# The second layer's projection with VectorE's step in another order

## The diff under test

In the cosine projection VectorE's step takes `subtract_high` first, ahead of the normalisation, instead of between `to_unit` and `sum_squares`. Every instruction, its sequence and its semaphores stay as they are, and so do the orders on the other engines and in the other kinds of projection.

```diff
             def step(j, u):
+                if cosine:
+                    run(subtract_high, j, u, -LAG)
                 run(normalize, j, u, XN)
                 if cosine:
                     run(to_unit, j, u, -1)
@@
                 if queries:
                     run(keep_latent, j, u, 0)
-                run(subtract_high, j, u, -LAG)
+                if not cosine:
+                    run(subtract_high, j, u, -LAG)
                 if plain or keys:
                     run(take_v, j, u, 0)
                 if cosine:
```

## What the kernel has to compute

```python
def rms_norm(x, scale):
    d = x.shape[-1]
    norm = jnp.linalg.norm(x, ord=2, axis=-1, keepdims=True)
    rms = norm * d ** (-0.5)
    return scale * (x / (rms + EPS))
B, N, C = x.shape
H = 16
hd = C // H
scale = hd ** (-0.5)
qkv = (x @ Wqkv).reshape(B, N, 3, H, hd)
qkv = jnp.transpose(qkv, (2, 0, 3, 1, 4))
q, k, v = (qkv[0], qkv[1], qkv[2])
q = rms_norm(q, q_scale)
k = rms_norm(k, k_scale)
attn = jnp.einsum('bhnc,bhmc->bhnm', q, k) * scale
...
x = x + _L1_attn_ref(_layernorm(x, axis=-1), L1_attn_Wqkv, L1_attn_Wproj, L1_attn_bproj, L1_attn_q_scale, L1_attn_k_scale)
```

## Where the time went without the edit

| what | value |
| --- | --- |
| time, median of three runs | 2339.08 us (2338.49 to 2341.52) |
| the profiled execution's own time | 2336.71 us |
| span of that execution | 2334.7 us |
| VectorE busy over the whole span | 1594.4 us (68%) |
| ScalarE busy over the whole span | 1323.7 us (57%) |
| TensorE matmuls busy over the whole span | 1692.6 us (72%) |
| GpSimd busy over the whole span | 790.7 us (34%) |
| first sum of squares to last, VectorE (31 steps) | 1482.7 to 1614.9 us |

### Profiler output for the unedited kernel

How to read it: one execution, slowest core, us unless ns; L and a number is a source line. 1 busy time by engine, 2 the same in 40 slices (tenths; PEclk the granted TensorE clock), 3 DMA queues, 4 the chain that set the end, 5 groups by cost and what they waited for, 6 DMA issues and landing times. The chain is left out here.

```text
span 2334.7 us, 58035 instructions
## 1 busy us (share of the span) xinstructions
PE 1692.6 (72%) x18220; PEld 1098.5 (47%) x18220; DVE 1594.4 (68%) x3058; ACT 1323.7 (57%) x2431; POOL 790.7 (34%) x1492
## 2 busy tenths in 40 slices
PE   3669999985554788888651697464799999751997
PEld 2424444444433455555451586232344444351886
DVE  7769999978966677777541132897799999652332
ACT  3658888882332676676510243476688888720443
POOL 4411111113444555555447254122111111055344
PEclk9779999998966899999955799787799999955999
DMA  5643333321224222222112565334332232142441
GB/s 164 211 95 106 112 102 111 105 77 48 68 93 140 71 77 81 78 77 80 33 53 102 184 228 177 104 126 127 82 81 80 81 80 78 32 138 86 125 119 53
DMA packets 254089, 237.29 MB, mean 102 GB/s; under 512 B 82307, under 2 KB 221663, under 8 KB 253968
## 3 DMA queue, kind: packets, MB, share of 16 engines
q1 hardware_dynamic: 242640, 210.73, 31.4%
q0 software_dynamic: 11328, 25.04, 3.1%
HBM read 142.13 MB, written 94.73 MB: 101 GB/s over the span
## 5 line engine op out<-in xcount | busy, mean ns | idle before, releaser
L1018 DVE TENSOR_REDUCE plain_neg<-plain_max 128x4 f32<-128x1024 f32 x512 | 607.3, 1219 | 91.0 <-PE plain_max L808 88.6
L1135 ACT ACTIVATE plain_prob<-plain_exp 128x1024 f32<-128x1024 f32 x512 | 510.0, 1022 | 55.8 <-PE plain_exp L897 49.6
L1018 DVE TENSOR_REDUCE causal_neg<-causal_max 128x6 f32<-128x768 f32 x256 | 238.8, 954 | 96.3 <-PE causal_max L815 95.0
L910 PE MATMUL plain_exp<-plain_prob,plain_vst 128*9 128x256 f32 x4096 | 271.6, 383 | 30.6 <-ACT plain_prob L1135 30.3
L1090 POOL TENSOR_TENSOR plain_msp<-plain_neg,plain_nil 128x16 bf16<-128x16 f32 x128 | 28.2, 220 | 679.7 <-DVE plain_neg L1018 679.7
L808 PE MATMUL plain_max<-kept_kst,kept_qst 48*128 48x256 bf16 x2048 | 193.6, 279 | 88.9 <-DVE plain_neg L1018 49.2
L1135 ACT ACTIVATE causal_prob<-causal_exp 128x768 f32<-128x768 f32 x256 | 196.9, 809 | 69.3 <-PE causal_exp L897 67.1
L897 PE MATMUL plain_exp<-kept_qst,kept_kst 50*128 50x256 bf16 x2048 | 200.8, 274 | 5.6 <-DMA kept_qst<-plain_mrow 4.2
L1099 POOL TENSOR_SCALAR_AFFINE_SELECT causal_prob<-causal_prob 128x512 f32<-128x512 f32 x256 | 162.3, 634 | 0.0
L910 PEld LDWEIGHTS plain_exp<-plain_prob,plain_vst 128*9 128x9 f32 x4096 | 87.5, 90 | 145.2 <-ACT plain_prob L1135 64.4
L808 PEld LDWEIGHTS plain_max<-kept_kst,kept_qst 48*128 48x128 bf16 x2048 | 77.3, 95 | 147.8 <-DVE plain_neg L1018 76.8
(11 more groups left out here) (306 smaller groups left out, 3708.5 us busy)
## 6 DMA issues: line engine op xcount, KB each, us to landing
kept_qst<-qk_stacks SPq DMA_DIRECT2D x192, 96.0 KB
kept_kst<-qk_stacks SPq DMA_DIRECT2D x192, 96.0 KB
e_wx<-w_experts SPq DMA_DIRECT2D x35, 514.5 KB
qk_stacks<-plain_parts SPq DMA_DIRECT2D x32, 384.0 KB, 2.6
kept_qst<-qk_stacks SPq DMA_DIRECT2D x192, 64.0 KB
kept_kst<-qk_stacks SPq DMA_DIRECT2D x192, 64.0 KB
qk_stacks<-cosine_parts SPq DMA_DIRECT2D x32, 384.0 KB, 2.6
slots<-plain_empty SPq DMA_DIRECT2D x16, 645.0 KB, 3.3
```

What stands on the lines that cost most here:

```text
L910: i = nc.tensor.matmul(place[32 * g:32 * g + VW, q0:T], vst[:, k, kt, h, :], prob[:, h // 2, h % 2, T * kt:T * kt + T - q0], start=kt == 0 ...
L1018: nc.vector.tensor_reduce(neg[:, k % 2, :, :, p].rearrange("p t x -> p x t"), scores, AX.X, ALU.max, negate=True).then_inc(s_read, 1)
L1135: nc.scalar.activation(prob[:, p, :, 0:SW], exp_ring[EXP_AT[p]][:, :, 0:SW], ACT.Exp, scale=SCALE)\
```

## Measured

The kernel now needs 1.4% more time.

The changed kernel takes 2374.10 us (median of three runs, 2371.29 to 2374.98) against 2339.08 us before: a ratio of 1.0144, 95% interval 1.0121 to 1.0167, or 35.0 us more. The profiled execution's span grew from 2334.7 to 2372.3 us.

What follows compares the result with a forecast made beforehand. The prediction took VectorE to bound the projection: a 1.83 us wait less 0.79 us of relief adds 1.04 us a step, 29 us over 28 steps, plus about 2 us at the end, giving 2370 us, between 2361 and 2385.

Steps and rivals of the forecast that it cites:

- VectorE bounds the projection: Cosine projection, steady stretch: VectorE is the limiting engine, busy 97.6 of 100 us, with 4.31 us per step.
- A wait of 1.83 us in each step: VectorE, ahead of the rest: idle until ScalarE's high part ends, 1.78 us, or an estimated 1.83 with the semaphore, every step.
- the 0.05 us that the prediction added for the semaphore: Between ScalarE's high part and VectorE's rest: the semaphore raises the wait from 1.78 to an estimated 1.83 us.
- The wait comes from the root at the head of ScalarE's step: ScalarE makes the high part of b-2 only after the root of b-1, which waits for VectorE's sums; 1.78 us idle.
- The normalisation gets back 0.79 us: VectorE's two normalising instructions no longer run beside GpSimd's low part, and fall from 1.38 to 0.59 us each step.
- A step of 5.35 us, 28 times 1.04 us, and 2 us for the end: VectorE's step grows by 1.04 us to about 5.35 us; 28 steps make 29 us, the last steps about 2 us.
- TensorE's and ScalarE's work still fits into the step: In the cosine projection, TensorE's and ScalarE's work of one step fits into the longer step of 5.35 us.
- The way to the faster side: At VectorE's rest: high part ready, no wait, only the relief of 28 times 0.79, or 22 us, giving 2317 us; no chance stated.

## Afterwards

### Why the prediction was right, and which reason in it was wrong

The main cause of the 35.0 us: with the rest (`subtract_high`) first in its step, VectorE waits for ScalarE's high part of the same sequence, the bf16 copy that the rest subtracts: 58.2 us in all, some 1.8 us in each step. When the rest was given the data of the sequence before, which lay ready, and no other instruction was changed, that idle time fell to 1.7 us and the kernel took 2336.05 us beside 2337.02 for the kernel before (ratio 0.9993, 0.9983 to 1.0002). The relief that comes with the new order, a shorter normalisation, is real, and it is smaller than the wait: 56.1 us more idle time against 21.1 us less normalisation.

Point by point:

- *VectorE bounds the projection, so idle time put into its step is paid in full.* Right. VectorE was busy 97.6 of 100 us in the steady stretch before, and 65.4 after. Of the 35.0 us, 34.7 lie between the first sums and the last rest of this projection.
- *A wait of 1.83 us in each step.* Right in size. The recorded idle time was 1.71 us in a step in which TensorE turned the units (the queries and keys at unit length) in 0.66 us, and 1.81 in one where that turn took 1.11 us. Neighbouring records overlap by about 0.08 us, so the mean of the steady steps, (58.2 - 2.7 of the last one) / 31 = 1.79, stands for an estimated 1.87. Of the 0.05 us that the prediction added for the semaphore the trace shows 0.04, from the end of the high part to the start of the rest.
- *The wait comes from the root at the head of ScalarE's step, which needs VectorE's sums.* This step failed. With the root moved behind the high part the idle time fell only from 58.2 to 51.2 us, and the kernel was still 28.3 us over the one before. The root is the later of two chains in the steps whose turn takes 0.66 us, by 0.38 us (1.71 us of wait with it, 1.33 without), and of no account in those whose turn takes 1.11 (1.81 and 1.79). What holds the rest for the other 1.3 to 1.8 us is the chain of its own sequence: VectorE makes the units just ahead of the sums, then TensorE turns them (0.66 to 1.11 us) and ScalarE scales and casts them (1.5 us together), and only the sums, about 0.94 us, lie between the units and the rest in the new order. The root hid this, because both ended nearly together. That they did is why the size came out although the prediction counted one of them alone, and that is luck in part. In the old order the rest of the sequence before, a whole normalisation and the next sequence's units lay in that gap as well.
- *The normalisation gets back 0.79 us, because GpSimd's low part (its subtraction for each sequence) moves beside the units, the sums and the wait.* Right. The pair of normalising instructions went from 1.38 to 0.60 us, 21.1 us over the projection. With 2 of 256 columns of the low part left, the kernel before became 20.0 us faster and the changed one kept its loss (ratio 1.0135 beside 1.0144), so the cost was on the path in the old order and off it in the new one. The instruction that runs beside the low part now, the sums, takes 1.02 us on the mean as it did. The Trainium skill, "SBUF — State Buffer", section "Who interferes with whom", says that VectorE and GpSimd share one pair of ports, taken for a whole instruction by `tensor_scalar` in a two-port mode and never by `tensor_reduce` on this chip. The trace agrees on both: the `tensor_scalar` pair was held up (1.38 us against 0.59) and the reduction was not.
- *A step of 5.35 us, 28 times 1.04 us, and 2 us for the end.* Slightly low. From the second sums to the thirtieth, 28 steps, it was 121.1 us before and 152.7 after, 1.13 us a step and 31.6 us; the last two steps and the tail gave 3.1 us. Together 34.7 instead of 31. The wait's 1.87 and the rest's 0.69 instead of 0.68 us are part of the difference. That TensorE's and ScalarE's work still fits into the step was right: they were busy 59.8 and 63.0 of 100 us.
- *The way to the faster side, the high part ready when VectorE comes.* It didn't happen, and its price was overrated too. With the data of the sequence before, which lay ready, the kernel gained nothing over the old order, where the prediction had 22 us: GpSimd's low part then met the rest, which went from 22.2 to 38.7 us, and VectorE waited 10.0 us instead of 3.6 for the squares that it sums.

The cause was shown from another side as well: with the normalisation put back ahead of the rest, and the units still behind it, the idle time fell to 36.6 us and the kernel took 20.8 us more than before instead of 35.0. In two neighbouring steps the rest began 1.71 and 1.80 us after the sums, as in the changed kernel: the high part came no later, so work that VectorE does ahead of the rest fills the wait.

### What to carry to other kernels

In a pipeline of in-order engines, measure for each instruction how long its input takes to come round through the other engines, and keep at least that much other work between the instruction that starts the round and the one that ends it: here the round through TensorE and ScalarE, from the end of the units to the start of the rest, took 2.3 us at the least, and the new order left 0.94 us. Before putting a wait down to the instruction that released it, ask which other chain ends just behind: moving the root gave 7 of 58 us. Moving a collision of two engines off the path has to be priced with the waits that the move makes: here it gave back 21.1 us and cost 56.1.

### What the runs showed of the hardware that was not expected

- GpSimd's 1.16 us subtraction also holds up a VectorE `tensor_tensor` with both inputs in SBUF: the rest took 1.54 us where it started 0.16 us behind GpSimd's instruction, against 0.69 us alone. It had been expected on the normalisation or the units. The Trainium skill, "SBUF — State Buffer", section "Who interferes with whom", states that a VectorE instruction with two SBUF inputs contends with a GpSimd instruction that reads SBUF. The trace agrees, with 1.54 us against 0.69.
- TensorE's granted clock, between its levels of 1.2 and 2.4 GHz, differed much with the same matmuls in a step: in the stretch from 1500 to 1600 us it was 0.98 of full speed in the old order without the low part (steps of 3.7 us), 0.81 in the kernel before (4.3 us), 0.73 in the changed kernel (5.4 us) and 0.80 in the changed kernel without the low part, whose steps are as long. So it doesn't go by the step's length alone, and what sets it stays open here. The median of one product with `Wqkv` went from 489 ns before to 844 ns after. Little of it reached the path: the idle time ahead of the rest was 1.71 us in the shortest steps, and all that the 31 steady steps had above it comes to 2.4 us.
- With the rest, the middle and low parts and the stores one step later, ScalarE waited 43.4 us ahead of its copy of the values for the store of the queries and keys four sequences back, which counts on the same semaphore as that of the values. The first instruction of `to_unit` also went from 6.0 to 29.8 us beside GpSimd's low part (1.10 us in one step). The kernel took 19.6 us more than before although the wait ahead of the rest was gone; how much of that each of the two costs stays open.
